# Low parts of the last stage behind the last shift, and its loads spread over two engines

## The diff under test

VectorE makes the eight odd and weight low parts of chunk 0 in one piece in the slot of the last shift (277), and its inversions of jobs 29, 30 and 31 come behind all of its slots. The outputs of chunk 1 are loaded by SyncE in slot 258. GpSimd loads the input rows of chunk 0 and the gate and up weights in slot 271, and no longer behind its slots; the other input rows and the down weights are loaded by SyncE behind the store of the last job's sums. Project of chunk 0 runs tile by tile, so that its first half is complete halfway. ScalarE takes the root of chunk 0 before the high parts of the gate and up weights, and the high part of the down weights behind that of chunk 0's h; VectorE makes the low parts of these weights behind norm_tokens(0), and of the down weights behind add_and_measure(1).

```diff
...
 
         for g in range(NG):
             self.high_outputs(e, 1, g)
+        root(0)
         e.wait_ge(self.weights_landed, 32)
         for n in range(2):
             e.activation(self.WTH[:, PART[n]], self.WTF[:, PART[n]], ACT.Copy).then_inc(self.w_high, 1)
-        root(0)
-        e.wait_ge(self.down_landed, 16)
-        e.activation(self.WDH[:, :, :], self.WDF[:, :, :], ACT.Copy).then_inc(self.w_high, 1)
         for c in range(NC):
             for a in range(DH):
                 e.wait_ge(self.h_filled, DH * c + a + 1)
...
                              scale=self.scale1[:, 2 + a:3 + a]).then_inc(self.h_full, 1)
             e.wait_ge(self.h_full, DH * c + DH)
             e.activation(self.hH[:, :, :], self.hF[:, :, :], ACT.Copy).then_inc(self.h_high, 1)
+            if c == 0:
+                e.wait_ge(self.down_landed, 16)
+                e.activation(self.WDH[:, :, :], self.WDF[:, :, :], ACT.Copy).then_inc(self.w_high, 1)
             for hb in range(HB):
                 e.wait_ge(self.gu_ready, HB * c + hb + 1)
                 if HB * c + hb >= 2:
...
         def add_and_measure(c):
 
             tiles = range(CB * c, CB * c + CB)
-            if c == 0:
-                e.wait_ge(self.rows_landed, 16 * NC)
+            if c <= 1:
+                e.wait_ge(self.rows_landed[c], 16 * (NC - 1 if c else 1))
             for k in range(2):
                 e.wait_ge(self.projected, 2 * c + k + 1)
                 rows = self.X[:, CB * c + 2 * k:CB * c + 2 * k + 2, :]
...
             r = self.rows(hb)
             v.tensor_tensor(self.AL[r, hb, :], self.AF[r, hb, :], self.AH[r, hb, :].bitcast(F32), ALU.subtract).then_inc(self.act_low, 1)
 
+        add_and_measure(0)
+        norm_tokens(0)
         for n in range(2):
             e.wait_ge(self.w_high, n + 1)
             v.tensor_tensor(self.WTL[:, PART[n]], self.WTF[:, PART[n]], self.WTH[:, PART[n]].bitcast(F32), ALU.subtract).then_inc(self.w_low, 1)
-        add_and_measure(0)
-        norm_tokens(0)
-        e.wait_ge(self.w_high, 3)
-        v.tensor_tensor(self.WDL[:, :, :], self.WDF[:, :, :], self.WDH[:, :, :].bitcast(F32), ALU.subtract).then_inc(self.w_low, 1)
         for c in range(NC):
             if c + 1 < NC:
                 add_and_measure(c + 1)
+            if c == 0:
+                e.wait_ge(self.w_high, 3)
+                v.tensor_tensor(self.WDL[:, :, :], self.WDF[:, :, :], self.WDH[:, :, :].bitcast(F32), ALU.subtract).then_inc(self.w_low, 1)
             for hb in range(HB):
                 e.wait_ge(self.silu_done, HB * c + hb + 1)
                 if hb == 0 and c:
...
 
     def project_first(self, e):
         e.wait_ge(self.wvo_low, PAIRS // 2)
-        for g in range(PAIRS):
-            if g % G == 0:
-                k = g // G
-                if k % 2:
-                    e.wait_ge(self.out_low_odd, G * (k // 2 + 1))
-                else:
-                    e.wait_ge(self.out_low, self.BY_POOL.index((0, k)) + 1)
-            for b in range(CB):
+        for b in range(CB):
+            for g in range(PAIRS):
+                if b == 0 and g % G == 0:
+                    k = g // G
+                    if k % 2:
+                        e.wait_ge(self.out_low_odd, G * (k // 2 + 1))
+                    else:
+                        e.wait_ge(self.out_low, self.BY_POOL.index((0, k)) + 1)
                 last = self.project_pair(self.ps[:, 2 + b, 0:D], 0, b, g)
-                if g == PAIRS - 1 and b % 2:
-                    last.then_inc(self.projected, 1)
+            if b % 2:
+                last.then_inc(self.projected, 1)
 
     def tensor(self, e):
         t_ = self.nc.tensor
...
             AH = sb(later, "act_hi", [P, HB, C], F32R)
             AF, AL = full_then_low("act_lo", [P, HB, C])
         outputs_landed = [[sem(f"outputs_landed_{c}_{g}") for g in range(NG)] for c in range(NC)]
-        weights_landed, down_landed, rows_landed = sem("weights_landed"), sem("down_landed"), sem("rows_landed")
+        weights_landed, down_landed, rows_landed = sem("weights_landed"), sem("down_landed"), [sem("rows_landed_0"), sem("rows_landed_1")]
 
         def load_outputs(e, c, g):
             cols = slice(C * CHUNKS[c], C * CHUNKS[c] + C)
             e.dma_start(OF[:, 1 - c % 2, G * g:G * g + G, :],
                         o_d[G * g:G * g + G, :, cols].rearrange("g p n -> p g n")).then_inc(outputs_landed[c][g], 16)
 
-        def load_rows(e):
+        def load_rows(e, chunks):
             xv = x.rearrange("a (t p) d -> p (a t) d", p=P)
-            for c in range(NC):
-                e.dma_start(X2[:, CB * c:CB * c + CB, :], xv[:, CB * CHUNKS[c]:CB * CHUNKS[c] + CB, :]).then_inc(rows_landed, 16)
+            for c in chunks:
+                e.dma_start(X2[:, CB * c:CB * c + CB, :], xv[:, CB * CHUNKS[c]:CB * CHUNKS[c] + CB, :]).then_inc(rows_landed[c > 0], 16)
 
         def load_gate_up(e):
             for n in range(2):
...
             OUTPUTS_AT = WEIGH[FIRST[SHORT]] + 14
             WVO_AT = STEPS - 14
             HIGHS = {OUTPUTS_AT + 4 * g: g for g in range(NG)}
-            LOWS = {OUTPUTS_AT + 4 * g + 4 + 2 * k: (g, k) for g in range(1, NG, 2) for k in range(G)}
-            WVO_LOWS = {WVO_AT + 3 + 3 * k: k for k in range(PAIRS // 2)}
+            LAST_SHIFT = WEIGH[-1] - 1
             EVEN_LOWS = {WEIGH[FIRST[TAIL]] + g // 2: g for g in range(0, NG, 2)}
 
             def inverses_of(k):
...
                                 load_set(s)
                         for k in summed_in(n - 1):
                             store_sums(k)
+                            if k + 1 == len(JOBS):
+                                e.wait_ge(probs_used, STEPS)
+                                load_rows(e, range(1, NC))
+                                load_down(e)
                         for k in summed_in(n - 2):
                             turn_sums(k)
                         for k in summed_in(n - 3):
...
                                 store(k)
                         if n == WEIGH[FIRST[SHORT]] + 2:
                             prefetch_over_ring()
-                    e.wait_ge(probs_used, STEPS)
-                    e.wait_ge(sums_ready, len(JOBS))
-                    load_down(e)
+                        if n == round_slots(ROUNDS - 1)[-1] + 2:
+                            e.wait_ge(q_low, ROUNDS)
+                            outputs_of(e, 1)
                     final.load_third(e)
                     for k in range(TAIL, len(JOBS)):
                         store(k)
...
                         for r in projected_in[n]:
                             multiply_rope(v, r, ps[:, bank_of("project", r), W:2 * W])
                         for k in summed_in(n - 3):
-                            invert(k)
-                        if n in LOWS:
-                            final.low_odd(e, *LOWS[n])
-                        if n in WVO_LOWS:
-                            final.low_wvo(e, WVO_LOWS[n])
+                            if k + 1 < TAIL:
+                                invert(k)
+                        if n == LAST_SHIFT:
+                            for k in range(PAIRS // 2):
+                                final.low_wvo(e, k)
+                            for g in range(1, NG, 2):
+                                for k in range(G):
+                                    final.low_odd(e, g, k)
+
+                    for k in range(TAIL - 1, len(JOBS)):
+                        invert(k)
                     final.vector(e)
 
                 @block.scalar
...
 
                         e.wait_ge(scored, 2 * STEPS)
                         e.wait_ge(q_projected, ROUNDS)
-                        outputs_of(e, 1)
-                        load_rows(e)
+                        load_rows(e, [0])
                         load_gate_up(e)
 
                     for n in range(SLOTS):
...
                             low_queries(e, r)
                         for m in weighed_in[n + 1]:
                             sum_probs(m)
+                        if n == STEPS - 1:
+                            prefetch_over_queries()
                         for k in summed_in(n - 6):
                             if k < TAIL:
                                 normalise(k)
                         if n in EVEN_LOWS:
                             final.low_outputs(e, 0, EVEN_LOWS[n])
-                    prefetch_over_queries()
                     for g in range(NG):
                         final.low_outputs(e, 1, g)
                     for k in range(TAIL, len(JOBS)):
```

## The computation

```python
h = layernorm(x) * (1 + ca) + sa
q_c  = rmsnorm(h @ wq_down.T) ; kv_c = rmsnorm(h @ wkv_down.T)      # ranks 128 and 64
q = concat([q_c @ wq_up.T, rope(q_c @ wq_rope.T)])                  # 16 heads, 128 + 64
k = concat([k_nope of (kv_c @ wkv_up.T), rope(h @ wk_rope.T)])      # v from the same product
p = softmax(causal(q @ k.T / sqrt(192)))
x = x + ga * ((p @ v) @ wo.T)                                       # wo: 256 x 2048
h = layernorm(x) * (1 + cb) + sb
x = x + gb * ((silu(h @ Wg.T) * (h @ Wu.T)) @ Wd.T)                 # 704 hidden, dequantised weights
```

## The kernel as it stood

| what | value |
|---|---|
| time of the profiled execution | 1077.45 us |
| its span | 1075.6 us |
| busy over the span: TensorE, VectorE, ScalarE, GpSimd | 95%, 79%, 71%, 73% |
| mean granted TensorE clock | 0.986 |
| last shift by VectorE ends | 902.16 us |
| last sum of columns by TensorE, the end of its attention work | 906.68 us, 2.37 us long |
| first matmul of the last stage (project chunk 0) | 909.86 us |
| transposes of chunk 0 begin | 933.12 us, after a wait of 5.7 us for VectorE |
| gate and up product of chunk 0 begins | 941.65 us |

### Its profile

The page is one execution under the profiler, slowest core; times in us unless marked ns, Lnnn a source line. Parts: engine busy times, 40 slices in busy tenths (PEclk is TensorE's granted clock), DMA queues, the critical chain, the costliest instruction groups (busy, mean ns, idle before and its releaser), DMA issues.

```text
span 1075.6 us, 16612 instructions
## 1 busy us (share of the span) xinstructions
PE 1017.5 (95%) x5550; PEld 661.9 (62%) x5550; DVE 850.2 (79%) x1337; ACT 763.8 (71%) x1227; POOL 789.8 (73%) x451
## 2 busy tenths in 40 slices
PE   5969999899999999999999999999999898799998
PEld 5967655455556554655565655655556454778887
DVE  5768998789798879989899989998899894453343
ACT  3567887768778878788787888888788866352342
POOL 2242697879799989898999999999899884440400
PEclk9889999999999999999999999999999999899999
DMA  9552102111111121212021110211412015620000
GB/s 273 189 197 60 45 21 61 56 49 37 54 60 55 35 81 31 74 36 75 16 60 40 52 33 26 75 36 55 138 55 66 16 40 168 221 79 21 20 16 24
DMA packets 81748, 73.77 MB, mean 69 GB/s; under 512 B 21472, under 2 KB 70112, under 8 KB 81408
## 3 DMA queue, kind: packets, MB, share of 16 engines
q1 hardware_dynamic: 78720, 65.11, 19.6%
q0 software_dynamic: 1824, 5.78, 1.5%
q10 hardware_dynamic: 1120, 1.84, 0.5%
HBM read 40.58 MB, written 15.07 MB: 52 GB/s over the span
## 4 chain that ended last, share of the span: by engine, by line
PE 50%; POOL 19%; issue 9%; DVE 7%; DMA 4%; ACT 3%; SPq 1%; POOLq 0%; DVEq 0%; ACTq 0%
PE ps L1452 19%; POOL acc L1683 15%; PE ps L1489 13%; PE ps L413 5%; PE ps L433 3%; PE ps L356 3%; PE ps L1439 2%; POOL QL L611 2%; DVE ring L1541 2%; PE ps L1479 2%; PE ps L1468 2%; DVE top L1557 1%; DMA wt_lo_first<-ffn_scratch 1%; ACT ring L1628 1%; DMA Ls<-l_scratch 1%
## 5 line engine op out<-in xcount | busy, mean ns | idle before, releaser
L1683 POOL TENSOR_TENSOR acc<-acc,ring 128x1024 f32<-128x1024 f32 x203 | 487.3, 2401 | 31.2 <-ACT ring L1628 9.9
L1628 ACT ACTIVATE ring<-ring 128x1024 f32<-128x1024 f32 x272 | 288.2, 1062 | 93.0 <-DVE ring L1541 91.7
L1541 DVE TENSOR_TENSOR ring<-ring,ps 128x1024 f32<-128x1024 f32 x272 | 324.9, 1206 | 4.5 <-PE ps L1479 1.1
L1623 ACT ACTIVATE ring<-ps 128x512 f32<-128x512 f32 x544 | 295.4, 596 | 30.3 <-DVE top L1557 16.2
L1557 DVE TENSOR_TENSOR top<-ps,top 128x512 f32<-128x512 f32 x420 | 277.3, 684 | 32.0 <-PE ps L1452 19.9
L1489 PE MATMUL ps<-ring,KN 128*64 128x512 f32 x1088 | 267.0, 609 | 3.2 <-ACT Osb L1634 3.2
L1452 PE MATMUL ps<-QH,k_hi 128*128 128x512 f32 x544 | 239.8, 441 | 14.6 <-ACT ring L1623 13.2
L1452 PE MATMUL ps<-QL,k_hi 128*128 128x512 f32 x544 | 214.2, 394 | 0.0
L1452 PE MATMUL ps<-QH,k_lo 128*128 128x512 f32 x544 | 213.1, 392 | 0.0
L1452 PEld LDWEIGHTS ps<-QH,k_hi 128*128 128x128 f32 x544 | 102.6, 189 | 138.5 <-issue 75.5
L1489 PEld LDWEIGHTS ps<-ring,KN 128*64 128x64 f32 x1088 | 65.2, 136 | 114.7 <-issue 91.9
(11 more groups left out here) (194 smaller groups left out, 1274.6 us busy)
## 6 DMA issues: line engine op xcount, KB each, us to landing
XW<-XS SPq DMA_DIRECT2D x128, 64.0 KB, 1.9
Qf<-RS SPq DMA_DIRECT2D x128, 64.0 KB, 2.0
o_scratch<-Osb SPq DMA_DIRECT2D x32, 256.0 KB, 2.2
RB<-r_scratch SPq DMA_DIRECT2D x62, 128.0 KB, 2.8
outputs_first<-o_scratch SPq DMA_DIRECT2D x12, 512.0 KB, 6.6
RT<-in_rope_q_dram SPq DMA_DIRECT2D x15, 256.0 KB, 3.2
QS<-qt_scratch SPq DMA_DIRECT2D x14, 256.0 KB, 3.0
X<-in_L_attn_x_dram SPq DMA_DIRECT2D x4, 512.0 KB, 9.1
```

The source lines that it names most:

```text
L1541: v.tensor_tensor(piece, piece, ps[:, MB:MB + 2, :], ALU.subtract).then_inc(shifted, 1)
L1623: e.activation(ring[:, PLACE[n], o, :], ps[:, bank_of("score", n, o), :], ACT.Copy).then_inc(copied, 1)
L1628: e.activation(piece, piece, ACT.Exp, scale=SCALE).then_inc(probs_ready, 1)
L1683: e.tensor_tensor(a, before, ring[:, PLACE[m], :, :], ALU.add).then_inc(probs_summed, 1)
```

## Measured

New time over old: 1.0037, so close to no change.

The kernel with the change took 1083.66 us (median of 20 runs, 1078.86 to 1087.49), the kernel before 1079.19 us beside it (20 runs). The ratio is 1.0037, 95% interval 1.0025 to 1.0050: it is slower by about 4.5 us. The profiled execution took 1083.38 us with a span of 1081.6 us.

What follows compares the result with a forecast made beforehand. VectorE was taken to set the pace from about 858 to 895 us. Gains of 4 (end of attention) + 2 (before the transposes) + 0.5 (clock) = 6.5 us gave 1072.5 us, range 1067 to 1078.

Steps and rivals of the forecast that it cites:

- 4 us at the end of attention: Low parts moved behind the last shift, where VectorE is idle: 4 us back, as TensorE has only about 3.8 us of room.
- 2 us before the transposes of chunk 0: TensorE's 5.7 us wait for chunk 0's normalised tokens: between 0.5 and 5 us come back, 2 taken.
- 0.5 us of clock: During TensorE's wait for chunk 0's normalised tokens: the clock no longer falls to 0.79, worth 0.5 us.
- VectorE sets the pace in the last slots: From about 858 to 895 us: VectorE is busy 14.60 of 15 us late in that stretch, TensorE 13.44.
- The room of TensorE: In two windows of the stretch from about 858 to 895 us: about 2.2 + 1.6 = 3.8 us, limiting the gain.
- The stretch keeps that gain: End of attention: the 4 us entered the sum whole, with no term for loads holding up small transfers.
- the sentence on the other side: Slot 258 outputs and rows hold up SyncE's small transfers, VectorE stalls at an inversion: about 1082 us; slower, chance 0.07.
- The last inversion comes at 921 to 926 us of the old axis: Before chunk 0's residual add: inversion, before at 921.72, delayed by job 29's inversion and 2.36 MB sharing SyncE's queue.

## Looking back

### Why the prediction was wrong

The main cause: the 2 MB load of chunk 1's outputs in slot 258 stands right ahead of the store of job 27's sums, 4 KB, which go out to memory and back. SyncE issued the load for 2.4 us first, and with the load in flight the transfer back could be issued only 6.89 us behind the store, and not 1.84. VectorE takes its work in order and stood 8.57 us at the inversion of that job, and the other engines behind it. With the load alone put into slot 271 the wait was 1.02 us, the stretch from job 27's row maxima to the last shift 78.96 us and not 86.96, and the kernel took 1073.83 us, where the changed kernel took 1083.66 and the one before 1079 to 1080.

The prediction was 1072.5 us (range 1067 to 1078, faster): 4 us at the end of attention, 2 us before the transposes of chunk 0 and 0.5 us of clock. Point by point:

1. *VectorE sets the pace in the last slots, and moving the low parts brings 4 us.* Right, and undersized. With that part alone the kernel before took 1072.46 us and not 1079.96, and the stretch from the row maxima of job 27 to the last shift was 5.53 us shorter. The room of TensorE was read from 850 us on, where the two windows left 3.7 us (3.8 as the prediction rounded it); two of the eight low parts lie before it, and TensorE had room there too:

```profile
820.00:850.00 30.00, 27.36 (x152) 15.77 (x151) 27.32 (x36) 23.81 (x39) 28.41 (x17) 1.00 0.19 53
```

```profile
829.94 2.30 DVE L265 TENSOR_TENSOR outputs<-outputs_first,out_hi_even 128x512 fp32r<-128x512 f32 x1
...
837.96 2.05 DVE L265 TENSOR_TENSOR outputs<-outputs_first,out_hi_even 128x512 fp32r<-128x512 f32 x1
```

   Between the row maxima of jobs 27 and 29, which these two stand between, the stretch fell from 39.71 to 36.09 us, 3.6 of the 5.5.

2. *The stretch keeps that gain.* This is the step that failed. The sum had no term for what the load in slot 258 does to attention; it stood only in the sentence on the other side, at about 1082 us, and slower had a chance of 0.07. That sentence named the mechanism rightly, the transfers of SyncE held up and VectorE in order behind them. The measured term is +8.0 us. It could have been priced from the trace of before: there a store of sums was issued at 904.50 us while GpSimd's loads were in flight, and the transfer behind it came only at 910.07, 5.57 us later:

```profile
904.50 0.52 SPq L1355 DMA_DIRECT2D l_scratch<-Lsb  x1
910.07 0.33 SPq L1361 DMA_DIRECT2D Ls<-l_scratch  x1
```

   There VectorE had nothing else to do. In slot 258 it has, and the sums had little time to spare: without the load VectorE still waited 1.02 us for them.

3. *The last inversion comes at 921 to 926 us of the old axis (the time axis of the kernel before), and 2 us come back before the transposes.* The mechanism was right, its size and so its sign were not. Behind the last shift the inversion came 25.0 us later and not 19.6, so near 927.2 on the old axis: the last job's sums needed 7.29 us to come back with 2.36 MB of rows and down weights just issued. (The prediction had priced those loads at some 8 us, and yet put the inversion no later than 926.) The reordered weight parts did bring what was expected of them (from the last inversion to the transposes 6.8 us and not 11.4), but the later inversion took 5.5, which leaves a loss of 0.9 us. With those loads moved behind the last inverses the transposes began 25.1 us behind the last shift and not 31.8.

4. *The clock no longer falls, 0.5 us.* It fell twice: to a mean of 0.67 from 933 to 942 us, and to 0.50 from 872 to 876. In the first stretch TensorE was busy for 3.08 us of 9; the second comes at the end of the wait for job 27's sums, in the four microseconds before which it was busy 0.69. The 0.5 us did not come: the stretch behind the transposes took 0.2 us longer.

```profile
933.00:942.00 9.00, 3.08 (x15) 3.09 (x16) 8.45 (x22) 4.56 (x6) 4.13 (x2) 0.67 0.55 178
```

The account of the trace: -5.1 us by the low parts and whatever else changed before the last shift (84.03 to 78.96 us, with the load moved), +8.0 by the load of slot 258, +0.9 before the transposes, +0.2 behind them, +4.0 us in all; 4.5 us were timed.

It is not the engine that issues the load. With the same load in the same slot issued by GpSimd, VectorE waited 7.83 us and the kernel took 1082.18 us; the store of the sums was slow again, and it was issued 2.9 us late because GpSimd, busy issuing, came late to a product that SyncE stores ahead of them. It is not the load's size or its being early either: issued by SyncE right behind the transfer of job 27's sums, 2.2 us later, it left a wait of 1.14 us and 1074.89 us. Nor does the late inversion of job 29 explain the loss: with it just as late but both groups of loads moved, the last inversion came 17.6 us behind the last shift, where it came 19.6 before. What it costs by itself no run shows; it is on the chain that ended last, since the store of job 30's sums follows the 7.4 us (911.89 to 919.33 us in the changed kernel) in which job 29's inverses go out, come back, are multiplied in and the product is stored.

What is open: the kernel with both groups of loads moved took 1070.35 us, that with the low parts alone 1072.46, and their intervals overlap, so that the rest of the change has shown no gain of its own. Its transposes begin 5.4 us sooner behind the last shift, but there is a new wait of 4.4 us, that of VectorE's first product of gate and up for the stores of the last two jobs, and the stretch behind the transposes is 4.8 us longer. Whether that wait goes when the stores are ahead of the loads was not tried.

### What to carry to other kernels

Before a large load is moved to an earlier place, list the small transfers that will be under way at that time, and ask for each which engine waits for it in program order: a 4 KB round trip that VectorE had waited 1 us for cost 8 us once a load of 2 MB was issued just ahead of it. Count the time that the issuing takes too (2.4 us for four transfers on SyncE, 2.9 us on GpSimd). Issue the load right behind such a transfer, not ahead of it; giving it to another engine did not help here. And when work is taken from the engine that sets the pace, time that part alone: here it was worth more than the whole of the change.

### What the hardware showed

A store of 4 KB was slowed by a load of 2 MB of its own queue and by one of another: 6.89 and 5.59 us from the store to the issue that waits for its landing, and 1.84 us without a load (859.06 to 860.90 us in the kernel with the load in slot 271).

```profile
859.06 0.53 SPq L1356 DMA_DIRECT2D l_scratch<-Lsb  x1
860.90 0.33 SPq L1362 DMA_DIRECT2D Ls<-l_scratch  x1
```

The Trainium skill (DMA: Bandwidth & Descriptors, section "Queues, rings and completion order") has each DMA engine take turns between the queues that have work for it. By that a small transfer on a queue of its own would pass most of a large load; here it gained 1.3 us of the 5 that the load cost it, and that with a load whose issuing began 4.7 us ahead of the store and not 2.4, so these two traces show little of such passing.

The same eight low parts of 128x512 on VectorE took 0.6 us each in a row behind the last shift, 4.98 us in all with GpSimd idle, and 11.8 us in all inside the slots. There the five that began while GpSimd was in the middle of an operation took 1.60 to 2.30 us, and the three that began when it was at the very end of one or stood idle took 0.63 to 0.68. Why that is so no run shows. That they were stretched was visible in the profile of before; that moving them gave 5.5 us back at the last shift was not.
